# A GNN layer on one core: gathers led by 14 steps instead of 16, filling products on TensorE and an early gelu before the node groups

## The diff under test

The lead of the gathers goes from 16 steps to 14; the number of gathers is the same. PE runs products whose results nobody reads: 40 once all scatter steps but the last have landed, and 6 each in the turns of node groups 1 and 2. ACT runs one gelu on a column ahead of the node groups.

```diff
-        LEAD = 16
+        LEAD = 14
...
+        gelu_first = sb("gelu_first", [P, 1])
...
             act.wait_ge(weights_in, 16 * 10)
             act.wait_ge(prep, 6)
+            nc.scalar.activation(gelu_first[:, :], bf2_col[:, 0:1], ACT.Gelu)
             node_turns(act, period)
...
                 if gin:
                     g = gin
+                    if g.low in (1, 2):
+                        keep_awake(6)
                     pe.wait_ge(n_zlo, g.done())
...
             pe.wait_ge(parts_ready, 2)
+
+            def keep_awake(count):
+                for _ in range(count):
+                    nc.tensor.matmul(ps_h[2][:, :], wf1_hi[:, 0:P], wf1_hi[:, :], start=True, stop=True)
+
+            pe.wait_ge(scattered, 16 * TILES * (STEPS - 1))
+            keep_awake(40)
             node_turns(pe, period)
```

## The computation

```python
h = jnp.maximum(_layernorm(x, axis=-1), 0.0)
xn = layernorm(h, g1, b1)
msg = jax.nn.relu(xn[src] + edge_attr)
aggr = jax.ops.segment_sum(msg, dst, num_segments=N)
h1 = (1.0 + eps_gin) * xn + aggr
h1 = jax.nn.relu(h1 @ Wg1 + bg1) @ Wg2 + bg2
x1 = h + h1
xn2 = layernorm(x1, g2, b2)
f = jax.nn.gelu(xn2 @ Wf1 + bf1, approximate=False) @ Wf2 + bf2
out = x + (x1 + f)
```

## Where the time went without the edit

| what | before |
|---|---|
| median of 3 runs | 1267.41 us (1267.37 to 1267.98) |
| profiled execution: time, span | 1267.24 us, 1265.5 us |
| PE, DVE, ACT, POOL busy | 85%, 84%, 71%, 86% |
| first scatter begins | 95.13 us |
| last scatter issued by | 352.6 us |
| granted clock of PE, 320 to 360 us | 0.50 |
| granted clock of PE, 360 to 370, 370 to 380 us | 0.67, 0.74 |
| granted clock of PE from 380 us on | 1.00 |

### One profiled run, no edit

One profiled execution on the slowest core, in us unless ns is written; L12 is line 12 of the kernel. 1 busy time (PEld: TensorE's weight loads), 2 busy tenths in 40 slices (PEclk: granted clock), 3 DMA queues, 4 the chain that ended last, 5 costly groups with the idle time before them and its releaser, 6 DMA issues.

```text
span 1265.5 us, 23814 instructions
## 1 busy us (share of the span) xinstructions
PE 1077.8 (85%) x5766; PEld 865.7 (68%) x5766; DVE 1056.7 (84%) x5054; ACT 901.8 (71%) x1967; POOL 1083.5 (86%) x1095
## 2 busy tenths in 40 slices
PE   2887845344049999999999999999999999999998
PEld 2777744344037777777777777777777777777775
DVE  4999963436069999999999999999999999999992
ACT  2333321112039999999999999999999999999995
POOL 6767888886659999999999999999999999999995
PEclk8989887666569999999999999999999999999999
DMA  8996443333321222222222222223222223222310
GB/s 307 410 362 137 70 57 50 38 39 31 26 65 61 91 85 92 85 92 84 93 83 94 81 95 80 97 79 98 77 99 77 100 76 101 76 100 77 100 59 34
DMA packets 79309, 125.31 MB, mean 99 GB/s; under 512 B 16333, under 2 KB 30285, under 8 KB 79170
## 3 DMA queue, kind: packets, MB, share of 16 engines
q1 hardware_dynamic: 51776, 104.16, 23.6%
q0 software_dynamic: 17600, 13.12, 7.4%
q10 hardware_dynamic: 9794, 6.50, 1.8%
HBM read 65.29 MB, written 58.46 MB: 98 GB/s over the span
## 4 chain that ended last, share of the span: by engine, by line
PE 70%; POOL 12%; DMA 11%; issue 5%; DVE 1%; ACT 1%; POOLq 0%; SPq 0%; DVEq 0%; ACTq 0%
PE ps_h L904 21%; PE ps_y L919 13%; POOL aggregate_table L375 10%; PE ps_g L965 7%; DMA aggregate_table<-fill_rows 7%; PE ps_zy L886 7%; PE ps_y L914 4%; PE ps_y L916 4%; PE ps_y L915 4%; PE ps_x L886 3%; DMA aggregate_table<-sums,where_i 3%; PE ps_a L950 2%; PE ps_a L951 2%; PE ps_a L952 2%; PE ps_g L962 2%
## 5 line engine op out<-in xcount | busy, mean ns | idle before, releaser
L496 ACT ACTIVATE hT<-ps_h,bf_all 128x512 f32<-128x512 f32 x392 | 270.9, 692 | 1.9 <-PE ps_h L904 1.1
L391 POOL TENSOR_TENSOR hT_lo<-hT,hT_hi 128x512 fp32r<-128x512 f32 x196 | 245.6, 1273 | 3.3 <-ACT hT_hi L501 3.3
L421 POOL TENSOR_SCALAR xn<-x,neg,r 128x128 f32<-128x128 f32 x392 | 197.4, 517 | 20.4 <-POOL r L415 20.4
L408 POOL TENSOR_TENSOR r<-var,neg_half 128x8 f32<-128x8 f32 x98 | 162.1, 1654 | 52.8 <-DVE var L772 52.8
L375 POOL DMA_INDIRECT aggregate_table<-sums,where_i x100 | 160.2, 1602 | 53.5 <-issue 28.1
L919 PE MATMUL ps_y<-hT,wf 128*128 128x512 f32 x392 | 200.4, 593 | 1.3 <-ACT hT L496 1.3
L904 PE MATMUL ps_h<-xT_hi,wf_hi 128*128 128x512 f32 x392 | 170.7, 436 | 0.6 <-DVE xT_lo L755 0.6
L829 DVE SCALAR_TENSOR_TENSOR z<-w,r,tab 128x128 f32<-128x128 f32 x392 | 125.2, 377 | 42.7 <-DMA tab<-aggregate_table 42.0
L904 PE MATMUL ps_h<-xT_hi,wf_lo 128*128 128x512 f32 x392 | 155.3, 396 | 0.0
L904 PE MATMUL ps_h<-xT_lo,wf_hi 128*128 128x512 f32 x392 | 154.6, 394 | 0.0
L501 ACT ACTIVATE hT_hi<-ps_h,bf_all 128x512 fp32r<-128x512 f32 x196 | 134.4, 686 | 0.0
(11 more groups left out here) (125 smaller groups left out, 2715.5 us busy)
## 6 DMA issues: line engine op xcount, KB each, us to landing
aggregate_table<-fill_rows SPq DMA_DIRECT2D x25, 1024.0 KB, 13.0
xn<-x_dram SPq DMA_DIRECT2D x98, 256.0 KB, 3.0
tab<-aggregate_table SPq DMA_DIRECT2D x98, 256.0 KB, 2.8
out_dram<-y SPq DMA_DIRECT2D x98, 256.0 KB, 2.0
attr<-edge_attr_dram ACTq DMA_DIRECT2D x24, 256.0 KB, 3.6
aggregate_table<-sums,where_i POOLq DMA_INDIRECT x100
xs<-x_dram,src_i POOLq DMA_INDIRECT x64, 5.2
wf<-L_gnn_Wf_dram SPq DMA_DIRECT2D x2, 256.0 KB
```

The source lines that it names most:

```text
L391: nc.gpsimd.tensor_tensor(hT_lo[:, c, :], hT[:, c, :], hT_hi[:, c, :].bitcast(f32), ALU.subtract).then_inc(n_gelu_lo, 1)
L408: nc.gpsimd.tensor_tensor(r12[k][:, :], var12[k][:, :], neg_half[:, :], ALU.pow).then_inc(n_r12, 1)
L421: last_xn2 = nc.gpsimd.tensor_scalar(xn2[g.slot(2)][:, j, :], x2[g.slot(2)][:, j, :], neg3[:, j:j + 1], r3[:, j:j + 1], ALU.add, ALU.mult)
L496: nc.scalar.activation(hT[:, c, :], ps_h[c % 3][:, :], ACT.Gelu, bias=bf1_all[:, c:c + 1]).then_inc(n_gelu, 1)
```

## Timing with the edit

Run time went up by 0.89%.

| what | before | changed |
|---|---|---|
| median of 6 runs | 1267.70 us (1267.31 to 1268.88) | 1279.27 us (1276.26 to 1281.46) |
| ratio, 95% interval | | 1.0089 [1.0079, 1.0100] |
| profiled execution: time, span | 1267.24 us, 1265.5 us | 1276.26 us, 1274.5 us |
| first scatter begins | 95.13 us | 92.50 us |
| scatter step 22 begins | 326.16 us | 335.43 us |

The profiled execution of the changed kernel is the fastest of its six, so its span shows a shift of 9.0 us where the medians show 11.6.

A forecast was written before the change was run, and what follows sets the result against it. GpSimd's in-order queue of scatters, 25 steps of four, was taken to set the end up to the first node group. 1267.4 us + 11.5 (edge part) - 4 (seam) = 1274.9 us, range 1270 to 1279.

The forecast's parts named there:

- the seam: Into the first node groups: higher clock shortens transposes, ps_a and ps_g products, and the gelu load moves away; -4 us.
- The new wait of scatter 22 for its sums: GpSimd ahead of scatter 22: it waits for sums held behind the last gather, in place of a 0.3 us gap; +10.2 us.
- Four longer steps: Scatter steps 18 to 21: eight gathers issued after them lengthen each from 9.6 to 10.4 us; about +2.3 us.
- an earlier start: Ahead of the first scatter: eight gathers fewer, only their 0.5 MB of traffic goes; perhaps 1 us gained.
- The edge part: GpSimd's gathers and scatters up to the last scatter step: +2.3 + 10.2 - 1 = +11.5 us.
- The table load: ACT's gelu table load of 1.28 us, mostly hidden behind PE work; moving it early gains 0.5 us.
- The 40 products delay nothing: PE ahead of the first node group: the products begin when step 23 has landed, 13 us before z; no delay.

## Looking back

### Why the prediction was right in its direction and its main term, and missed the seam

The forecast was 1274.9 us, range 1270 to 1279, slower with a chance of 0.87. The kernel took 1279.27 us against 1267.70 us, ratio 1.0089 [1.0079, 1.0100], which is slower, and above the point by 4.4 us and just past the upper end of the range. The kernel before, too, measured 0.3 us more than the 1267.4 us that the sum started from; nearly all of the rest is the term of the seam.

**Main cause.** The shorter lead puts the last two of the 100 gathers behind scatter step 21 instead of step 17. The edge work is one in-order pipeline, so the sums of step 22 come only after the statistics of step 24, for which that gather is needed. GpSimd, which issues gathers and scatters in one order, then stands idle for 10.96 us ahead of scatter 22 (2.50 us before, for the landing of step 21). Moving those two gathers alone, with the lead left at 16, gave the same wait of 10.98 us and +10.8 us; a lead of 14 alone gave +11.1 us; a lead of 15 with the rest of the change gave +0.9 us, which is within the uncertainty of nothing (ratio 1.0004 [0.9995, 1.0014]).

**The new wait of scatter 22 for its sums, +10.2 us: right, and 0.5 us small.** It was read from the kernel before, where 10.5 us lie between the end of the last gather's issue and the sums of step 22, less the gap of 0.3 us that stands ahead of a scatter anyway. In the changed kernel 10.2 us lie between the two, the scatter begins 0.8 us after the sums are written, and GpSimd's idle time is 10.96 us: +10.7 us.

**Four longer steps, +2.3 us, and an earlier start, -1 us: right together, not one by one.** In the two profiled executions steps 18 to 21 took 52.0 us (283.39 to 335.43) against 39.6 us (286.56 to 326.16). That is +12.4 us, of which the prediction had 12.5: 10.7 us are the new wait, and 1.8 us what the eight gathers, now issued in these steps, add to them, where 2.3 were forecast. The first scatter came 2.6 us earlier rather than 1. How much of that start the change keeps is not shown: scatter steps 0 to 17 took 191.4 us before and 190.9 us in the changed kernel, but 192.7 and about 196 us in two other kernels with a lead of 16, so this stretch differs by more than the term. The edge part as a whole was forecast at +11.5 us; a lead of 14 alone measured +11.1 us.

**The seam, -4 us: wrong, and this is the failed step.** The filling products were taken to raise the clock for the whole of the first groups. Alone, with the lead at 16, fillers and early gelu measured +0.7 us, ratio 1.0007 [0.9997, 1.0016]. The 40 products did raise the clock: in the changed kernel it was 1.00 from 360 to 370 us, that is 2.4 GHz. But between their end at 366.3 us and the next 512-wide products at 370.25 us TensorE had 0.66 us of work, with waits of 1.64 and 1.69 us around it, and those products ran at the 1.2 GHz level again (granted clock 0.50 from 370 to 376 us). The ps_g products of group 0 took 2.08 us, no less than the 1.98 us before. Group 1 did gain: its ps_g products took 1.16 us against 2.07 before, and from the first z to the first hidden-layer product it was 17.8 us against 18.4. "HAM oscillation — how this bites in real kernels" in "TensorE: Matmul & The Clock Gate" of the Trainium skill describes bursts of products each of which starts cold because the wait for a DMA ahead of it let the clock drop. This trace agrees in the drop, with two waits for VectorE of at most 1.69 us.

With the lead at 16, the early gelu and 80 filling products in place of 52, 28 of them in the waits behind the first transposes, the granted clock stayed at 1.00, the ps_g products of group 0 took 1.16 us, and the kernel was 3.0 us faster than the one before (1266.06 against 1269.04 us, ratio 0.9977 [0.9967, 0.9986]). So the 4 us were too large by about 1 us even for a seam at full clock, and the change did not bring that clock about. That run has more fillers as well as other places for them; that the places and not the number made the difference is likely from its trace, where TensorE nowhere waits longer than 0.53 us before the second group's transposes are through, but it is not isolated.

**The table load, 0.5 us of those 4: given back, as far as the traces tell.** It lasts 1.28 us and did move to an idle place; "What ACT_TABLE_LOAD costs" in "ScalarE: Activation LUTs" of the Trainium skill has 1283 ns for the load, and the trace agrees. The drain of about 1380 ns that it adds for a switch does not show here: in the kernel before the first gelu begins 0.02 us after the load ends, and the load 0.02 us after the instruction ahead of it. The six fillers in the turn of group 2, though, cost time: with the change's additions alone they run for 1.55 us ahead of ps_a products whose operand was ready 0.3 us after they began. From the first hidden-layer product to the ps_g products of group 2 it was 4.45 us before, 4.54 us with the change's additions alone, and 3.60 us in the run with 80 fillers, which has the early load but not these six. That run changed several things at once, so this split is read from the traces, not isolated.

**The 40 products delay nothing: right.** They end at 366.3 us in the changed kernel, and the transposes of the first z begin at 367.9 us, as soon as z is written.

### What to carry to other kernels

When one in-order queue issues both the loads of a pipeline and its results, find the last load: every result that the pipeline's order puts behind it must still be at least that chain (here 10 us) away in the queue. Here the cost was a step and not a slope: one step of lead less cost nothing that could be told, the next cost 11 us. And products that filled TensorE's idle time ahead of the first node group gave nothing measurable until the short waits between the first real products were filled as well; look at the granted clock of the real work, not of the fillers.

### What the runs showed of the hardware that was not expected

In the changed kernel TensorE's granted clock fell from 1.00 to 0.50 though no single wait was longer than 1.7 us: ahead of the fall stood two such waits with 0.66 us of transposes between them.

The kernel before has a fall too, which its means of 0.67 and 0.74 hide. Its clock rose at about 365 us, fell at about 368.4 us in a wait of 2.98 us, and rose again at about 375 us, so that the transposes of group 1 ran at the high level (0.60 us for four) and its ps_g products at the low one (timeline, then windows of one microsecond):

```profile
365.10 0.60 PE L886 MATMUL ps_zy<-ident,z 128*128 128x128 f32 x4
...
368.68 0.79 PE L950 MATMUL ps_a<-zT_hi,wg_hi 128*128 128x512 f32 x1 [2.98 <-DVE zT_lo L780]
...
371.10 2.07 PE L965 MATMUL ps_g<-wg,aT 128*128 128x128 f32 x8 [0.35 <-ACT aT L527]
```

```profile
366.00:367.00 1.00, 0.00 (x0) 0.00 (x0) 1.00 (x6) 1.00 (x4) 0.93 (x1) 1.00 0.39 148
...
371.00:372.00 1.00, 0.90 (x4) 0.90 (x5) 0.96 (x8) 0.47 (x3) 1.00 (x3) 0.50 0.00 0
```

In two of the runs with fillers the clock fell a second time. With a lead of 15 it was at about 378 us. With a lead of 14 and the copy of the sums and the rows' places put at the head of each turn, the four xn2 transposes at 384.76 us took 1.12 us and the hidden-layer products behind them ran at the low clock, although the clock had been full just before. Only with the gaps filled did it stay up throughout.
